# The last expert group by token halves, with the norm and first queries of half 0 between the products of half 1, and the first head step in another order

### Which function is being tuned?

```python
x = x + tanh(g_xattn[0]) * _L0_xattn_ref(_layernorm(x), ctx, ...)
# experts
logits = xn @ gate_weight.T            # xn = _layernorm(x)
combine = ...                          # top 8 of 32, cut at 0.8, renormalised
def body(acc, params):                 # one expert
    w_gu, w_d, ce = params
    g, u = split(xn @ w_gu.T, 2)
    return acc + (silu(g) * u) @ w_d.T * ce[:, None]
x = x + tanh(g_ffn[0]) * out
# heads
q = rmsnorm((_layernorm(x) @ Wq).reshape(B, Sq, 16, 128), gq)
k = rmsnorm((ctx @ Wk).reshape(B, Skv, 16, 128), gk)
attn = softmax(einsum('bqhd,bkhd->bhqk', q, k) / sqrt(128))
x = x + tanh(g_xattn[1]) * (attn @ (ctx @ Wv)).reshape(B, Sq, 2048) @ Wo
x = x + tanh(g_ffn[1]) * _L1_ffn_ref(_layernorm(x), ...)
```

### Which lines change?

- The units of the last group are done in the order (tile 0, half 0), (1, 0), (2, 0), (0, 1), (1, 1), (2, 1), in place of tile by tile with both halves. Buffers and banks of a unit go by the unit's parity, not by its half.
- The sum of half 0 is scaled, turned back, added and normed while TensorE makes products of half 1; `xt_transpose` and four of the `PH` products come before the last down products, the other four after them, between the first keys and queries.
- The buffers of the head stage are laid out in another order, so that `ctxhi`, `ctxlo`, `khi`, `klo`, `PTlo` and `kn` don't lie on the last group's weights.
- In the first head step, TensorE makes the eighth `PH` product after the turned squares of the queries, and ScalarE and VectorE write the next head's queries and keys ahead of the exponentials and reciprocals. A small instruction loads the table of Exp earlier.

```diff
--- before.py
+++ after.py
@@ -164,17 +164,19 @@
             return t
-        ctxhi = put3("ctxhi", [P, TILES, CDIM], F32R)
-        ctxlo = put3("ctxlo", [P, TILES, CDIM], F32R)
+        Pm = [put3(f"Pm{i}", [P, 2, 2, SEQ]) for i in range(2)]
+        PThi = put3("PThi", [P, 2, 2, SEQ], F32R)
         qhi = put3("qhi", [P, HALF], F32R)
         qlo = put3("qlo", [P, HALF], F32R)
         qsq = put3("qsq", [P, HALF])
-        kn = put3("kn", [P, HTILES, HD])
+        assert a3[0] == R + 18432
+        ctxhi = put3("ctxhi", [P, TILES, CDIM], F32R)
+        ctxlo = put3("ctxlo", [P, TILES, CDIM], F32R)
         khi = put3("khi", [P, HALF], F32R)
         klo = put3("klo", [P, HALF], F32R)
-        Pm = [put3(f"Pm{i}", [P, 2, 2, SEQ]) for i in range(2)]
-        PThi = put3("PThi", [P, 2, 2, SEQ], F32R)
         PTlo = put3("PTlo", [P, 2, 2, SEQ], F32R)
+        kn = put3("kn", [P, HTILES, HD])
+        assert ends["hidlo1"] <= ends["kn"] - 4 * HTILES * HD and ends["kn"] <= R + 37888
         ohi = put3("ohi", [P, HALF], F32R)
...
@@ -315,7 +317,13 @@
-        PRODUCT_BANKS = (3, 4, 5, 6, 7, 1, 7, 7)
+        PRODUCT_BANKS = (4, 5, 6, 7, 4, 1, 7, 7)
+        FINAL = 2 * (EXPERT_TILES - PARTS)
+        FINAL_UNITS = ((0, 0), (1, 0), (2, 0), (0, 1), (1, 1), (2, 1))
+        HALF0_DONE = FINAL + 3
@@ -401,7 +409,7 @@
-            sp.wait_ge(down, 2 * EXPERT_TILES)
+            sp.wait_ge(w_lo, EXPERT_TILES)
             load_wq(0, 0)
@@ -502,14 +510,7 @@
             pool.wait_ge(k_scaled, 4 * TILES)
-            pool.wait_ge(down, 2 * EXPERT_TILES)
             norm_keys(0, 0, 0)
-            for b in range(2):
-                rstd_of((8 + b, 2 * b))
-            pool.wait_ge(ctx_split, 1)
-            nc.gpsimd.tensor_tensor(ctxlo[:], ctxn[:], f32(ctxhi[:]), ALU.subtract).then_inc(ctx_split, 1)
@@ -533,7 +534,8 @@
                 N = n + h * HEADS
-                softmax_norm(N, par, 0)
+                if at != 0:
+                    softmax_norm(N, par, 0)
                 if at + 2 <= LAST:
@@ -541,6 +543,8 @@
                     query_scale(N + 1, 1 - par)
+                if at == 0:
+                    softmax_norm(0, par, 0)
                 softmax_norm(N, par, 1)
@@ -562,10 +566,15 @@
             query_weights_low(0)
+            for b in range(2):
+                rstd_of((8 + b, 2 * b))
+            pool.wait_ge(ln_out, 20)
+            pool.wait_ge(ctx_split, 1)
+            nc.gpsimd.tensor_tensor(ctxlo[:], ctxn[:], f32(ctxhi[:]), ALU.subtract).then_inc(ctx_split, 1)
+            pool.wait_ge(k_turned, 1)
+            norm_keys(1, 0, 1)
             query_weights_low(1)
             query_scale(0, 0)
-            pool.wait_ge(k_turned, 1)
-            norm_keys(1, 0, 1)
             all_heads(head_pool)
@@ -676,24 +685,48 @@
                 moe_act(m)
-            moe_act(GROUPS - 1, last=True)
             def block_end(k, acc, scale):
                 act_(OT[k % 2][:, 0, :], bank[acc][:], ACT.Copy, scale=scale).then_inc(out_first, 1)
-            for h in range(2):
-                s.wait_ge(down, 2 * EXPERT_TILES - 1 + h)
-                block_end(h, h, tg[:, 1:2])
+            def final_silu(p):
+                b = p % 2
+                s.wait_ge(gate_mm, FINAL + p + 1)
+                s.wait_ge(h_ok, FINAL + p - 1)
+                act_(act[b][:], bank[4 + 2 * b][:], ACT.Silu).then_inc(silu, 1)
+            def final_high(p):
+                b = p % 2
+                s.wait_ge(h_ok, FINAL + p + 1)
+                s.wait_ge(down, FINAL + p - 1)
+                act_(hidhi[b][:], hid[b][:], ACT.Copy).then_inc(h_hi, 1)
+            for p in range(3):
+                final_silu(p)
+                final_high(p)
+                if p == 1:
+                    split_high(EXPERT_TILES - 1, PARTS - 1, GROUPS - 1, True)
+            final_silu(3)
+            s.wait_ge(down, HALF0_DONE)
+            block_end(0, 0, tg[:, 1:2])
+            final_high(3)
+            final_silu(4)
+            final_high(4)
+            final_silu(5)
+            final_high(5)
+            act_(ctxhi[:], ctxn[:], ACT.Copy).then_inc(ctx_split, 1)
+            act_(table_out[:], ones[:], ACT.Exp).then_inc(exp_table, 1)
             def head_product_high(j):
                 s.wait_ge(prod_mm, j + 1)
                 act_(PHhi[:, 2 * j:2 * j + 2, :].rearrange("p a b -> p (a b)"), bank[PRODUCT_BANKS[j]][:], ACT.Copy).then_inc(prod_hi, 1)
-            for j in range(6):
+            xt_high(2, (0, 2), 0)
+            for j in range(4):
                 head_product_high(j)
-            act_(ctxhi[:], ctxn[:], ACT.Copy).then_inc(ctx_split, 1)
-            xt_high(2, (0, 2), 0)
+            s.wait_ge(down, 2 * EXPERT_TILES)
+            block_end(1, 1, tg[:, 1:2])
@@ -727,15 +760,18 @@
                     out_high(N - 2)
+                if at == 0:
+                    query_high(1)
+                    keys_high(1)
                 softmax_exp(N, par, 0, at in (0, 1))
-                if at != LAST:
+                if at not in (0, LAST):
                     query_high(N + 1)
                 if at == 0:
                     head_product_high(7)
                 else:
                     probs_high(N - 1, 0)
                     probs_high(N - 1, 1)
-                if at != LAST:
+                if at not in (0, LAST):
                     keys_high(N + 1)
@@ -745,7 +781,9 @@
             keys_high(0)
+            head_product_high(4)
             query_high(0)
+            head_product_high(5)
             head_product_high(6)
@@ -976,7 +1014,20 @@
                 moe_vec(m)
-            moe_vec(GROUPS - 1, last=True)
+            def final_hidden(p):
+                t, h = FINAL_UNITS[p]
+                b = p % 2
+                v.wait_ge(silu, FINAL + p + 1)
+                V.tensor_tensor(act[b][:], act[b][:], CE[:, GROUPS - 1, tile_cols(h, HALF)], ALU.mult).then_inc(weighted, 1)
+                v.wait_ge(up_mm, FINAL + p + 1)
+                v.wait_ge(weighted, FINAL + p + 1)
+                V.tensor_tensor(hid[b][:], bank[5 + 2 * b][:], act[b][:], ALU.mult).then_inc(h_ok, 1)
+            def final_low(p):
+                b = p % 2
+                v.wait_ge(h_hi, FINAL + p + 1)
+                V.tensor_tensor(hidlo[b][:], hid[b][:], f32(hidhi[b][:]), ALU.subtract).then_inc(h_lo, 1)
...
@@ -1065,20 +1112,24 @@
                     query_weights_high(N + 2, 16 * (N + 3))
+                if at == 0:
+                    query_low(1)
+                    keys_low(1)
+                    query_squares(1)
                 softmax_recip(N, par, 0)
-                if at != LAST:
+                if at not in (0, LAST):
                     query_low(N + 1)
                 if at == 0:
                     head_product_low(7)
                 else:
                     probs_low(N - 1, 0)
                     probs_low(N - 1, 1)
-                if at != LAST:
+                if at not in (0, LAST):
                     keys_low(N + 1)
                 if at == HEADS + 1:
                     v.wait_ge(head_out, HEADS)
                     block_end(2, 1, tg[:, 2:3])
-                if at != LAST:
+                if at not in (0, LAST):
                     query_squares(N + 1)
@@ -1098,22 +1149,36 @@
+            v.wait_ge(ce_ld, 16 * (GROUPS - 1))
+            for p in range(3):
+                final_hidden(p)
+                final_low(p)
+            final_hidden(3)
+            v.wait_ge(down, HALF0_DONE)
+            block_end(0, 2, tg[:, 1:2])
+            final_low(3)
+            final_hidden(4)
+            residual(0, 0, 0)
+            final_low(4)
+            new_stats(0, 0)
+            residual(0, 1, 2)
+            new_stats(0, 1)
+            final_hidden(5)
             query_weights_high(0, 16)
-            for i in range(2):
-                residual(0, i, 2 * i)
-                new_stats(0, i)
-            head_product_low(0)
-            ln_half(2)
-            for j in range(1, 3):
+            ln_apply(8, 0)
+            final_low(5)
+            ln_apply(9, 2)
+            xt_low(2, (0, 2), 0)
+            for j in range(4):
                 head_product_low(j)
-            xt_low(2, (0, 2), 0)
-            head_product_low(3)
+            v.wait_ge(down, 2 * EXPERT_TILES)
+            block_end(1, 3, tg[:, 1:2])
             keys_low(0)
             head_product_low(4)
-            head_product_low(5)
             query_low(0)
             query_weights_high(1, 32)
             query_squares(0)
+            head_product_low(5)
             head_product_low(6)
@@ -1262,12 +1327,12 @@
-            def down_half(it, t, h, first, last):
+            def down_half(it, t, h, first):
                 n2 = it * 2 + h
                 pe.wait_ge(h_lo, n2 + 1)
                 for o in range(OT_):
                     w = slice(2 * DIM + o * P, 2 * DIM + (o + 1) * P)
-                    ins = three(mm, bank[2 * o + h][:], whi[t][:, w], wlo[t][:, w], hidhi[h][:], hidlo[h][:], first, last)
```

(87 more changed lines are left out.)

### Where does the old version spend its time?

How to read it: one execution, slowest core, us unless ns; L and a number is a source line. 1 busy time by engine, 2 the same in 40 slices (tenths; PEclk the granted TensorE clock), 3 DMA queues, 4 the chain that set the end, 5 groups by cost and what they waited for, 6 DMA issues and landing times.

```text
span 581.3 us, 9520 instructions
## 1 busy us (share of the span) xinstructions
PE 559.1 (96%) x3108; PEld 476.8 (82%) x3108; DVE 441.6 (76%) x897; ACT 317.4 (55%) x694; POOL 313.4 (54%) x306
## 2 busy tenths in 40 slices
PE   6999999999999999997799999999999999989996
PEld 4788788888888888875699999989999988877885
DVE  2877487878888788748788788878899999846543
ACT  3865533333334333335677777767777777753432
POOL 3434365756657566304566666756677788621000
PEclk9997999999999999999899999999999999999998
DMA  7700331221212210000012222211111111110001
GB/s 225 302 2 0 78 114 66 80 72 45 90 65 79 68 49 27 0 10 19 30 60 81 79 78 82 81 55 57 55 55 55 52 50 45 38 43 12 1 14 59
DMA packets 24867, 35.99 MB, mean 62 GB/s; under 512 B 3101, under 2 KB 20061, under 8 KB 24573
## 3 DMA queue, kind: packets, MB, share of 16 engines
q1 hardware_dynamic: 24828, 35.51, 18.7%
HBM read 25.93 MB, written 1.18 MB: 47 GB/s over the span
## 4 chain that ended last, share of the span: by engine, by line
PE 90%; ACT 3%; DVE 3%; DMA 1%; issue 1%; SPq 1%; POOL 1%; DVEq 0%; ACTq 0%
PE bank L275 26%; PE bank L276 25%; PE bank L277 25%; PE bank L1378 5%; PE bank L1352 2%; PE bank L1335 2%; DMA x<-in_x 1%; PE bank L1308 1%; PE bank L1204 1%; PE bank L1314 1%; ACT kraw L596 1%; PE bank L1230 1%; ACT A L604 1%; POOL ctxlo L512 0%; DVE qlo L1026 0%
## 5 line engine op out<-in xcount | busy, mean ns | idle before, releaser
L651 ACT ACTIVATE hidhi<-hid 128x512 fp32r<-128x512 f32 x48 | 30.3, 632 | 117.9 <-DVE hid L955 107.3
L713 ACT ACTIVATE Pm<-bank,nbias,qsc 128x256 f32<-128x256 f32 x128 | 72.2, 580 | 40.1 <-DVE nbias L1040 40.1
L525 POOL TENSOR_TENSOR Pm<-Pm,prec 128x512 f32<-128x512 f32 x64 | 66.6, 1041 | 46.0 <-DVE nbias L1040 27.9
L458 POOL TENSOR_TENSOR wlo<-wraw,whi 128x768 fp32r<-128x768 f32 x24 | 44.1, 1839 | 71.0 <-ACT whi L657 71.0
L951 DVE TENSOR_TENSOR act<-act,CE 128x512 f32<-128x512 f32 x48 | 65.7, 1368 | 17.7 <-ACT act L645 17.7
L275 PE MATMUL bank<-XThi,wlo 128*128 128x512 f32 x192 | 74.8, 389 | 0.0
L277 PE MATMUL bank<-XTlo,whi 128*128 128x512 f32 x192 | 74.7, 389 | 0.0
L276 PE MATMUL bank<-XThi,whi 128*128 128x512 f32 x192 | 74.7, 389 | 0.0
L470 POOL TENSOR_TENSOR ksq<-kraw 128x512 f32 (+1 forms) x32 | 44.2, 1380 | 14.3 <-DVE kss L835 9.5
L1036 DVE TENSOR_REDUCE smax<-bank 128x2 f32<-128x512 f32 x64 | 43.8, 685 | 8.9 <-PE bank L277 8.7
L517 POOL TENSOR_TENSOR qsc<-qss,mhalf 128x4 f32<-128x4 f32 x32 | 33.6, 1050 | 29.8 <-DVE qss L1032 29.5
(11 more groups left out here) (187 smaller groups left out, 1646.2 us busy)
## 6 DMA issues: line engine op xcount, KB each, us to landing
wraw<-in_moe SPq DMA_DIRECT2D x24, 384.0 KB, 3.0
wqraw<-in_wq SPq DMA_DIRECT2D x32, 128.0 KB, 2.3
phhi<-PHhi SPq DMA_DIRECT2D x32, 128.0 KB, 2.0
phlo<-PHlo SPq DMA_DIRECT2D x32, 128.0 KB, 2.1
CE<-combine SPq DMA_DIRECT2D x7, 512.0 KB
wo<-in_wo SPq DMA_DIRECT2D x1, 2048.0 KB, 13.7
wff<-in_wff SPq DMA_DIRECT2D x10, 192.0 KB, 2.8
x<-in_x SPq DMA_DIRECT2D x2, 512.0 KB, 5.7
```

Source lines behind the costliest of these rows:

```text
L458: nc.gpsimd.tensor_tensor(wlo[t][:], wraw[t][:], f32(whi[t][:]), ALU.subtract).then_inc(w_lo, 1)
L525: nc.gpsimd.tensor_tensor(pm, pm, prec[par][:, b, :].unsqueeze(2).broadcast_to([P, 2, SEQ]), ALU.mult).then_inc(s_norm, 1)
L713: act_(Pm[par][:, b, i, :], bank[4 + b][:, tile_cols(i, SEQ)], ACT.Exp, bias=nbias[:, b, i:i + 1], scale=qsc[par][:, 2 * b + i:2 * b + i + ...
```

### What were the times without the change?

| | |
|---|---|
| time, median of 3 (lowest to highest) | 581.56 us (580.98 to 582.7) |
| profiled execution, time / span | 583.1 / 581.3 us |
| PE, DVE, ACT, POOL busy | 559.1, 441.6, 317.4, 313.4 us |
| PE on the chain that ended last | 90% of the span |
| mean granted TensorE clock | 0.987 |

### What was expected?

TensorE was taken as the bound until the experts end, then waiting for the norm and first queries. Waits of +5 us, clock -1.7 and other short waits about -0.5 gave +2.8: 584.3 us, range 581.0 to 587.0.

### Did it help?

The kernel now needs 1.0% more time.

The changed kernel takes 588.2 us (median of 4, 587.07 to 588.45) against 582.1 us (median of 4): 1.0104 times the time before, 95% interval 1.0088 to 1.012. That is slower, as forecast, by 6.1 us where 2.8 us were forecast, and above the range. The profiled execution took 588.31 us, its span is 586.5 us.

A forecast was written before the change was run, and what follows sets the result against it.

The forecast's parts named there:

- The main cause: Last expert group: tile 2's first unit moves up one place, so TensorE waits for its low weights, about +3.7 us.
- the term for the clock: First head step, 281 to 286 us, granted clock 0.66 before: if it then stays at full, -1.7 us.
- The norm's wait: Before the turning of half 0's norm: TensorE waits 3 us in place of 1.5 plus 1.8, booked as -0.3.
- The gain in the first head step: At the second head's squares: the step wins 1.2 of its 2.0 us of waiting, booked as -1.2.
- The delay of the second scores behind late exponentials: First head step: the second exponential comes later and holds the second scores for about 1.5 us, booked as +1.5.
- The keys' wait: Before the first keys: the last scaling of banks 1 and 3, covered by products before, costs +1.5 us.
- The sum: Experts' end through first head step: +3.7 -0.3 +1.5 -1.2 +1.5 = +5; with clock -1.7 and short waits -0.5, +2.8 us.

### Why was the prediction right in direction and wrong in size?

**The main cause was named, and measures as said.** The cause of the loss is a wait of TensorE in the last expert group, for weights that three split-weight buffers can't hold earlier. The last tile's first unit was moved one place forward, while its weights can be written only when the buffer's older tile has had its last down products. The forecast was about 3.7 us, though the rows it rests on give 242.56 - 239.02 = 3.5 us; the profile after shows 3.39 us. With buffers of its own for that tile the changed kernel takes 584.4 us in place of 588.2 (590.6 when measured again), and with that one wait added to the kernel before it takes 588.8 us in place of 582.4; in the profile of that run the clock falls behind the wait in the same way (2.9 us lost), and the part of the kernel from the experts' start to the fourth query is 5.0 us longer.

**The step that failed is the term for the clock.** The prediction booked -1.7 us, for the clock falling no more at 281 to 286 us. It did stay up there, which may be luck: in the old order of the first head step the clock fell there in only two of four profiles, and in the new order in none of four. But it fell to 0.50 in the new wait and stayed down for more than 5 us of full work behind it, 2.8 us lost, and once more behind the wait before the turning, 1.7 us. Forecast -1.7, measured 2.8 + 1.7 - 1.7 = +2.8: this term alone is off by 4.5 us, and it is the whole miss between the 2.8 us forecast and the 7.4 us that the part of the kernel from the experts' start to the fourth query lost. (The median rose by only 6.1 us; in the profiles, 2.2 us come back outside this part, 1.5 of them from a shorter fall of the clock ahead of the experts that the change doesn't touch.) Of this 7.4 us, 6.4 us are the wait with its clock (the same part is 6.4 us shorter with own buffers). The Trainium skill, "TensorE: Matmul & The Clock Gate", section "HAM oscillation — how this bites in real kernels", says that gaps of TensorE bring its clock to the half and that work behind them starts slow; the windows agree, with 0.50 granted from 241 to 246 us. The prediction read the fall of 281 to 286 us in the profile before and didn't ask what the new wait would do.

**The norm's wait was short by 1.2 us, for a cause that the diff shows.** It was forecast that TensorE waits 3 us before turning the norm of half 0; it waited 4.21 us. VectorE's remaining units were counted, GpSimd's order wasn't: the new code puts the low part of the first query weights ahead of the two powers, and that instruction waits for a copy that VectorE makes only after the last unit's multiplications. With the powers first the wait is 2.6 us and the kernel takes 2.8 us less (581.5 against 584.4 us, both with own buffers). The Trainium skill, the same page, section "Architectural detail: the array is 16× 32×32, not 1× 128×128", calls ScalarE's and VectorE's queues strictly first in, first out, and GpSimd's so for each of its cores; the trace agrees for GpSimd, where the variance, ready at 259.5 us, was read at 263.8 us.

**The gain in the first head step wasn't there.** The prediction took 1.2 us off the wait of 2.0 us at the second head's squares. It measured 2.1 us. In the new order ScalarE writes the queries early, but VectorE takes up their low part only behind both maxima and both biases of the first scores, from 282.9 to 285.4 us of the profile after. The delay of the second scores behind late exponentials was foreseen at 1.5 us; it is 1.1 us, where 0.5 us of another wait stood. Putting the old order of this step back shortened the part named above by 0.9 us; the times (582.9 and 584.4 us) don't separate it.

**The keys' wait** for the last scaling of the sums was foreseen at 1.5 us and is 0.9 us.

**The sum.** The waits of TensorE went from 1.5 + 1.8 + 0.7 + 2.0 + 0.5 + 0.7 = 7.2 us to 3.4 + 4.2 + 0.9 + 0.3 + 2.1 + 1.1 + 0.7 = 12.7 us, or +5.5 us with small gaps of 0.2 us and less left out; TensorE's whole idle time in this part went from 7.7 to 12.6 us, or +4.9. The forecast booked +5 before the clock; its terms add up to 5.2, with which it would have come to 3.0 in place of 2.8 us. So what the forecast said of waits was good to half a microsecond in sum, with errors that cancel, and what it said of the clock was wrong in sign.

**What stays open.** With own buffers, the powers first and the old order of the first head step together, the kernel takes 583.4 us, no better than the kernel before, and its profile shows the clock falling twice, which costs 3.4 us. With own buffers and the powers first alone, the clock stays up from the experts' start to the fourth query, and this part takes 233.1 us against 235.3, of which 1.7 us are a fall that only the kernel before has. So, apart from the clock, the overlap of half 0's norm with half 1's products is worth 0.5 us there and 1.4 us in the run with all three; no median shows it, and whether the new order of the first head step helps the clock is not settled. Only one execution of each kernel is profiled (two of the changed one), so how often the clock falls at each wait isn't known.

### What carries over to other kernels?

When units of work are put in another order, follow each unit's operands back to their buffers: the order of use also sets when a buffer comes free, and a unit moved forward by one place can meet weights that couldn't be made yet. Price a new wait of TensorE with the slow work that can follow it: here 3.4 us of waiting cost 6.4 us. A gain that rests on a fall of the clock in one profile is a gain only in the executions that have that fall. And where a chain is moved, look at what stands ahead of it in the queue of each engine on it, for an instruction that waits for something unrelated.

### What did the runs show of the hardware that was not expected?

- A wait of 2.6 us before the turning brought the clock to the half in one profile (own buffers, powers first and the old first head step together: 0.62 granted from 259 to 263 us) and not in another with the same wait of 2.64 us (own buffers and powers first), whose windows show 1.00:

```profile
258.00:262.00 4.00, 1.52 (x7) 0.94 (x5) 3.90 (x9) 2.44 (x3) 2.15 (x3) 1.00 0.06 16
262.00:266.00 4.00, 3.84 (x22) 3.53 (x23) 2.37 (x5) 3.05 (x7) 2.36 (x1) 1.00 0.08 23
```

- Executions of one kernel lie in steps: the ten with own buffers, powers first and the old first head step at 578.4, 581.0, 581.6 and seven from 583.1 to 583.5 us, with mean clocks of 0.995, 0.990, 0.990 and 0.985 to 0.986. In these ten the time follows the granted clock; in the ten with own buffers alone it does so less strictly (585.6 us at 0.987, 584.3 at 0.985). A gain of 1 to 2 us in this kernel has to be read from waits and marks in the trace; the medians of four to ten executions don't show it.
